# An audio tower on one core: the second attention rewritten from single heads to steps of a pair of heads

## The chip, the core and the metric

The kernel runs on one core of a Trainium2 chip (trn2). The core has four compute engines with instruction streams of their own: TensorE (PE in the rows), VectorE (DVE), ScalarE (ACT) and GpSimd (POOL), and SyncE (SP), which issues DMAs here. They meet only at semaphores. The metric is the device time of one execution in microseconds (us), lower is better.

## What is computed

Eight batches of 64x256 input become 256 tokens of 128 channels (a convolution with nine taps); everything is float32 but for the first attention's operands. Then four residual stages follow, with `ln` a layer norm without weights:

```python
h = tokens(x)                                     # 8 x 256 x 128
h = h + fourier_attention(ln(h))                  # 8 heads of 16: a product of sines, to the 4th power
h = h + top1_expert(ln(h))                        # 16 experts, one chosen for a whole batch
z = ln(h)
dots = einsum('bhqd,bhkd->bhqk', q(z), k(z)) * 64 ** -0.5       # 8 heads of 64
a = einsum('bhqk,bhkd->bhqd', softmax(dots), v(z))
h = h + einsum('bne,ce->bnc', heads_joined(a), Wo) + z          # the second attention
h = h + top2_experts(ln(h))                       # 8 experts of 128 -> 256 -> 128, all computed, weighted
```

## The kernel before

Tokens lie 128 to a tile of `h`, two tiles per batch, 16 in all. Each engine has its own block of code, and the order of its instructions is the order in which the code emits them.

**First attention.** 64 heads (8 batches by 8), each in two slots: `slot` index u runs from -4 to 127, then through 20 drain slots to 147. TensorE's `fill` (L1275) makes the arguments of the sines, `attend` (L1287) the weighted values. VectorE, ScalarE and GpSimd multiply and divide the sines; GpSimd's `quotient` (L444 to L479, `num_x` last) finishes a head some slots after its products. `side` puts small work of the batch ahead and the batch behind into a slot: layer norm (GpSimd's `layer_scale`, L397 to L410), projections, and the top-1 expert of the batch behind, in one PSUM bank, `SIDE`. The last batch's tail runs in the drain slots.

**Second attention.** It begins when `ffn_added` says that the last batch's expert is added (L1317). `ln_math` (VectorE) makes all batches' norms; `turn_norm1`, `project_in` (six matmuls per batch: L1336 for q and k, L1340 for v) prepare a batch. A batch then has 16 steps, one for a row tile u of 128 tokens and a head g. TensorE's `pe_batch` issues in a step: the logits of the next step (L1351, 64 rows of weights, 256 columns moving), the two transposes of this step's probabilities (L1358), the two value products of the step behind (L1369, `prob_t` as weights, 64 columns moving). Around them: VectorE takes row maxima (L988), ScalarE exponentials with row sums (L720), VectorE copies the transposed probabilities from PSUM (L994) and, once per row tile, divides the values by the row sums (`norm_o`). `turn_o1` transposes the joined heads (L1380), `project_out` (L1390, four matmuls) multiplies by `wo`, `add_wo` adds to `h`. The next batch's projections stand between the steps 5 to 10. Batches 1 to 6 run in a hardware loop (`Fori`).

**Experts.** After the last batch: norm of all 16 tiles (L774), their transposes (L1250), the router's logits (L1442) and the routing for all tiles on VectorE (L1056 to L1099), then 32 expert steps in a loop over four groups of four tiles: `hidden` (L1470), `rectify` (ScalarE, L755), `second` (L1479), the weighted sum on VectorE (L1124). One DMA of 1 MB writes `h` (L369).

## Time and profile before

| what | value |
|---|---|
| median of three runs | 1631.89 us (1629.59 to 1631.97) |
| the profiled execution | 1632.1 us, its span 1630.3 us |
| busy in the span | PE 1173.8, DVE 1255.2, ACT 1007.7, POOL 1042.7 us |
| first attention's slots | to about 1164 us |
| drain, last expert, first projections | 1164 to 1216 us |
| second attention's steps | 1216 to 1470 us |
| norm and routing | 1470 to 1503 us |
| experts | 1503 to 1625 us |

The span runs from the first to the last recorded instruction of that execution; 1.8 us of its time lie outside. Times in the rows below are us from the span's start. In a row of a timeline stand the start, the duration, the engine (SPq is SyncE's queue), the line, the operation and what it writes and reads, how many instructions the row joins, and in square brackets how long the engine had been idle before it and what ended that. A matmul's recorded duration overlaps the next one's, so costs on TensorE are differences of starts. A float32 matmul makes two records. `pair` is any PSUM bank, `num`, `den`, `eight` are buffers of the first attention that the second one uses again.

### The profile page before, as it was taken

To read this page: it belongs to the slowest core of one execution; us is meant where nothing else is said; L and a number is where in the kernel's file an instruction comes from. 1 tells how busy PE (TensorE), PEld (TensorE's weight loads), DVE (VectorE), ACT (ScalarE), POOL (GpSimd) and SP (SyncE) were. 2 spreads that over 40 slices of the span, in tenths; PEclk is the share of its full clock that TensorE was granted. 3 is DMA by queue.
4 is the path that set the end of the run, shared out by engine and by line. 5 is a ranking of instruction groups with operands and counts; after the bars stand their busy time and mean duration, and the time that the engine had idled before them with its cause. 6 is when DMAs were issued, how large, how long until landed. Compare 5 with 4: busy or idle time off the path is not lost.

```text
span 1630.3 us, 18750 instructions
## 1 busy us (share of the span) xinstructions
PE 1173.8 (72%) x5140; PEld 589.5 (36%) x5140; DVE 1255.2 (77%) x1690; ACT 1007.7 (62%) x1462; POOL 1042.7 (64%) x757
## 2 busy tenths in 40 slices
PE   4557666766766676676667666666459999996998
PEld 3113222322322232232223222222236666764776
DVE  0898999889889988988998899999524556554332
ACT  2777777677777777777776777777423333332332
POOL 3599999989989998998999899899900000000000
PEclk9999999999999999999999999999997999995999
DMA  2300000000000000000000000000000000000000
GB/s 65 92 18 15 8 6 22 15 6 18 16 8 5 22 15 6 15 17 8 6 19 15 6 15 18 7 8 0 2 2 1 1 0 0 0 1 1 1 0 26
DMA packets 29019, 20.66 MB, mean 13 GB/s; under 512 B 6524, under 2 KB 25574, under 8 KB 28934
## 3 DMA queue, kind: packets, MB, share of 16 engines
q1 hardware_dynamic: 28358, 19.43, 4.5%
q8 instruction: 33, 0.54, 0.1%
q14 instruction: 52, 0.43, 0.1%
q10 hardware_dynamic: 576, 0.26, 0.1%
HBM read 12.33 MB, written 7.34 MB: 12 GB/s over the span
## 4 chain that ended last, share of the span: by engine, by line
PE 43%; DVE 26%; issue 19%; ACT 6%; POOL 5%; SPq 1%; DMA 0%; DVEq 0%; ACTq 0%; POOLq 0%
DVE num L923 15%; PE pair L1275 10%; DVE rec_pair L937 5%; PE pair L1351 5%; PE pair L1479 4%; PE pair L1287 4%; PE pair L1470 3%; PE pair L1369 3%; PE pair L1358 3%; ACT den L629 2%; PE pair L1156 2%; PE pair L1336 2%; DVE den L930 2%; ACT pair L642 2%; PE pair L1390 1%
## 5 line engine op out<-in xcount | busy, mean ns | idle before, releaser
L1275 PE MATMUL pair<-q_op,k_op 10*128 10x512 bf16 x2048 | 534.4, 603 | 387.2 <-DVE num L923 312.7
L930 DVE SCALAR_TENSOR_TENSOR den<-pair,den 128x1024 f32<-128x1024 f32 x384 | 462.0, 1218 | 59.3 <-PE pair L1275 56.3
L642 ACT ACTIVATE pair<-pair 128x1024 f32<-128x1024 f32 x384 | 381.3, 1006 | 139.1 <-PE pair L1275 138.1
L923 DVE SCALAR_TENSOR_TENSOR num<-pair,num 128x1024 f32<-128x1024 f32 x384 | 443.2, 1200 | 25.5 <-ACT pair L642 25.5
L1275 PEld LDWEIGHTS pair<-q_op,k_op 10*128 10x128 bf16 x2048 | 97.3, 100 | 745.7 <-DVE num L923 429.0
L629 ACT ACTIVATE den<-pair 128x1024 f32<-128x1024 f32 x128 | 131.1, 1024 | 129.7 <-PE pair L1275 129.7
L466 POOL TENSOR_TENSOR eight<-eight 128x1024 f32<-128x1024 f32 x64 | 150.3, 2348 | 69.2 <-ACT eight L648 69.2
L444 POOL TENSOR_TENSOR eight<-den 128x1024 f32<-128x1024 f32 x64 | 150.8, 2357 | 9.4 <-DVE den L930 9.4
L444 POOL TENSOR_TENSOR eight<-num 128x1024 f32<-128x1024 f32 x64 | 154.4, 2413 | 2.0 <-DVE num L923 2.0
L475 POOL TENSOR_TENSOR eight<-eight 128x1024 f32<-128x1024 f32 x64 | 150.7, 2355 | 0.0
L1287 PEld LDWEIGHTS pair<-v_ext,weight 128*128 128x128 f32 x512 | 118.6, 322 | 73.4 <-issue 60.7
L636 ACT ACTIVATE num<-pair 128x1024 f32<-128x1024 f32 x128 | 131.1, 1024 | 18.7 <-PE pair L1275 10.7
L1287 PE MATMUL pair<-v_ext,weight 128*128 128x17 f32 x512 | 132.2, 380 | 12.0 <-ACT weight L661 12.0
L720 ACT ACTIVATE prob<-pair,neg_max 128x256 f32<-128x256 f32 x128 | 60.7, 474 | 129.0 <-DVE neg_max L988 128.5
L937 DVE RECIPROCAL rec_pair<-den_pair 128x128 f32<-128x128 f32 x128 | 120.7, 943 | 5.2 <-POOL den_pair L473 5.1
L988 DVE TENSOR_REDUCE neg_max<-pair 128x1 f32<-128x256 f32 x128 | 54.1, 423 | 89.5 <-PE pair L1351 88.8
L1124 DVE SCALAR_TENSOR_TENSOR h<-pair,eight,h 128x128 f32 (+1 forms) x128 | 36.3, 345 | 82.1 <-PE pair L1479 81.8
L755 ACT ACTIVATE hid<-pair,b_sb 128x512 f32<-128x512 f32 x64 | 44.0, 687 | 79.7 <-PE pair L1470 76.9
L1351 PE MATMUL pair<-num 64*128 64x256 f32 x256 | 92.1, 443 | 0.9 <-DVE den L984 0.9
L444 POOL TENSOR_TENSOR den_f<-eight 128x512 f32<-128x512 f32 x64 | 81.7, 1277 | 5.0
L451 POOL TENSOR_TENSOR ratio<-num_x,rec_pair 128x512 f32<-128x512 f32 x64 | 81.3, 1270 | 5.0
L479 POOL TENSOR_TENSOR num_x<-num_f,den_f 128x512 f32<-128x512 f32 x64 | 81.3, 1270 | 5.0
(190 smaller groups left out, 1667.3 us busy)
## 6 DMA issues: line engine op xcount, KB each, us to landing
k_op<-k_pieces SPq DMA_DIRECT2D x256, 12.0 KB
q_op<-q_pieces SPq DMA_DIRECT2D x256, 12.0 KB
q_pieces<-piece SPq DMA_DIRECT2D x48, 64.0 KB, 1.5
k_pieces<-piece SPq DMA_DIRECT2D x48, 64.0 KB, 1.6
xs<-in_x SPq DMA_DIRECT2D x16, 64.0 KB, 2.9
w_sb<-in_w SPq DMA_DIRECT2D x1, 1024.0 KB
out<-h SPq DMA_DIRECT2D x1, 1024.0 KB, 5.1
q_op<-in_q_rows SPq DMA_DIRECT2D x16, 40.0 KB
```

The source lines that it names most:

```text
L444: return nc.gpsimd.tensor_tensor(dst, src[:, :, 0:n], src[:, :, n:2 * n], ALU.mult)
L466: nc.gpsimd.tensor_tensor(den8, den8, scale_f, ALU.mult).then_inc(den_scaled, 1)
L475: nc.gpsimd.tensor_tensor(num8, num8, scale_f, ALU.mult).then_inc(num_scaled, 1)
L629: nc.scalar.activation(den[u // 2 % 2][:, u % 2, :], pair[PAIR["d0"]][:, :], ACT.Copy, scale=LANE_SCALE).then_inc(act_done["d0"], 1)
L636: nc.scalar.activation(num[u // 2 % 2][:, u % 2, :], pair[PAIR["n0"]][:, :], ACT.Sin).then_inc(act_done["n0"], 1)
L642: nc.scalar.activation(a[:, :], a[:, :], ACT.Sin).then_inc(act_done[c], 1)
L923: nc.vector.scalar_tensor_tensor(n, pair[PAIR[c]][:, :], scale, n, ALU.mult, ALU.mult).then_inc(taken[c], 1)
L930: nc.vector.scalar_tensor_tensor(d, pair[PAIR[c]][:, :], 1.0, d, ALU.mult, ALU.mult).then_inc(taken[c], 1)
L937: nc.vector.reciprocal(rec_pair[:, cols], den_pair[:, cols]).then_inc(rec_done, 1)
L1275: mm = nc.tensor.matmul(a[:, t * 512:(t + 1) * 512], k_op[j][r:r + ROWS, lane, par * P:(par + 1) * P], q_op[j][r:r + ROWS, :, lane, :], st ...
L1287: mm = nc.tensor.matmul(bank[ATTEND][:, t * (DH + 1):(t + 1) * (DH + 1)], weight4[i % 2][:, kt, t * P:(t + 1) * P], v_ext[:, i, kt, :], st ...
L1351: nc.tensor.matmul(bank[4 + m % 2][:, 0:L], q1[z][r:r + D1, g // 2, u * P:(u + 1) * P], k1[z][r:r + D1, g // 2, :], start=True, stop=True) ...
```

## The change

The loops are gone: all code is emitted unrolled as `tick(t)` for t = 0 to 63, 32 ticks for pairs of heads and 32 for the expert steps; ticks 0 to 19 are each followed by one of the drain slots, so the second attention's first ticks stand among the drain's instructions.

- **Batch 0** gets its norm and projections within the first attention, in slots 111 to 126 (`FIRST_IN` on TensorE, `layer_scale("at")` and `add_norm` on GpSimd, copies on ScalarE and VectorE).
- **A pair tick** takes both heads of a pair and both row tiles. Logits: four matmuls, head by head (e outside, u inside), each head in a bank of its own out of three. Exponentials: 4x256. The division by the row sums moves to the probabilities: `share_out` on GpSimd, 128x1024. Then eight transposes, copied by ScalarE (head 0) and VectorE (head 1); and four value products with v as weights (64 columns) and 256 columns moving, head e to output partitions 64e on, in bank `SIDE`. Values thus come out transposed, so `turn_o1` and its copy go; `keep_o1` copies 128x256.
- **Beside them** in a tick: one of transposing the next batch's norm, `project_out` (eight matmuls for a batch), router logits, or the transposes for the experts, all in `SIDE`, and projections in bank 3. Each batch's layer norms ("at", "mo") go to `layer_scale`, and routing is done per group of four tiles from tick 23 on.
- **Output**: four DMAs, one after each group.

TensorE, the middle of the second attention. Before, one step with the projection before and after it (L1336 and L1340 projections, L1351 logits, L1358 transposes, L1369 values):

```order
L1336 MATMUL pair<-norm_t,wk_sb 128x256 x2
L1351 MATMUL pair<-num 128x256
L1358 MATMUL pair<-ident,prob 128x128 x2
L1369 MATMUL pair<-den,prob_t 128x64 x2
L1340 MATMUL pair<-wv_sb,norm_t 128x512
```

Now, tick 4 and the start of the next (L1388 logits, L1198 transposes of the norm, L1308 projection of v, L1402 transposes, L1429 values, L1442 output projection):

```order
L1388 MATMUL pair<-prep 128x256 x4
L1198 MATMUL pair<-ident,nrm_at 128x128 x2
L1308 MATMUL pair<-wv_sb,at_t 128x512
L1402 MATMUL pair<-ident,num 128x128 x8
L1429 MATMUL pair<-den 64x256 x4
L1308 MATMUL pair<-wv_sb,at_t 128x512
L1388 MATMUL pair<-prep 128x256 x4
L1442 MATMUL pair<-wo_sb,eight 128x128 x8
```

Each kind comes once per pair, four or eight matmuls at a time, and the value products move 256 columns instead of 64.

TensorE, the hand-over between the attentions. Before, the last batch's expert (L1203 to L1216), then the second attention's start:

```order
L1172 MATMUL pair<-ident,nrm_ffn 128x128 x2
L1203 MATMUL pair<-gate_w_sb,tok_sum 1x16
L1212 MATMUL pair<-w_sel,nrm_t_ffn 128x128
L1213 MATMUL pair<-b_sel,ones 128x128
L1212 MATMUL pair<-w_sel,nrm_t_ffn 128x128
L1213 MATMUL pair<-b_sel,ones 128x128
L1216 MATMUL pair<-gate,ones 128x1
L1250 MATMUL pair<-ident,norm 128x128 x2
L1336 MATMUL pair<-norm_t,wq_sb 128x256 x4
L1336 MATMUL pair<-norm_t,wk_sb 128x256 x4
L1340 MATMUL pair<-wv_sb,norm_t 128x512 x2
L1351 MATMUL pair<-num 128x256 x2
```

Now the ticks 0 to 2 begin ahead of what is left of the drain (L1344 is `attend`, L1248 to L1252 the expert of the last batch but one):

```order
L1388 MATMUL pair<-prep 128x256 x4
L1198 MATMUL pair<-ident,nrm_at 128x128 x2
L1344 MATMUL pair<-v_ext,weight_1 128x17 x4
L1388 MATMUL pair<-prep 128x256 x4
L1248 MATMUL pair<-w_sel,nrm_t_ffn 128x128
L1249 MATMUL pair<-b_sel,ones 128x128
L1248 MATMUL pair<-w_sel,nrm_t_ffn 128x128
L1249 MATMUL pair<-b_sel,ones 128x128
L1252 MATMUL pair<-gate,ones 128x1
L1388 MATMUL pair<-prep 128x256 x4
L1304 MATMUL pair<-at_t,wq_sb 128x256 x2
L1402 MATMUL pair<-ident,den 128x128 x8
```

Three pairs' logits now stand ahead of the drain's end, and the first transposes wait for GpSimd. There, behind the last head's `quotient` (L419 to L454, as before), `share_out` (L469) comes next, then the norm's scale:

```order
L448 TENSOR_TENSOR den_pair<-head 128x256
L450 TENSOR_TENSOR eight<-eight 128x1024
L419 TENSOR_TENSOR head<-eight 128x512
L454 TENSOR_TENSOR head<-head 128x512
L469 TENSOR_TENSOR den<-den,row_rec 128x1024
L362 TENSOR_TENSOR lnw_at<-agg_at,eps_col 128x2
```

L454 is the last operation of `quotient` (`num_x`, L479 before). Nothing of the second attention stood on GpSimd before. The diff, cut:

```diff
+        prob = [t.rearrange("p (e u k) -> p e u k", e=2, u=2)
+                for t in (den[0][:, 1, :], num[1][:, 0, :], num[1][:, 1, :])]
+        prob_t = [den[1][:, z, :].rearrange("p (e n) -> p e n", e=2) for z in range(2)]
+        o1 = [eight[:, z].rearrange("p a (g t) -> p (a g) t", t=L) for z in range(2)]
+        route = eight[:, 2].rearrange("p a n -> p (a n)").rearrange("p (i t e) -> p i t e", i=8, t=NT)
...
+            def share_out(p):
+                pool.wait_ge(rec1_made, p + 1)
+                a = prob[p % 3].rearrange("p e u k -> p (e u) k")
+                nc.gpsimd.tensor_tensor(a, a, row_rec[:, p % 4, :].unsqueeze(2).to_broadcast([P, 4, L]),
+                                        ALU.mult).then_inc(p_norm, 1)
+            for t in range(NTICK):
+                if 0 <= t - 1 < NPAIR:
+                    share_out(t - 1)
+                if t == 3:
+                    ratios(NHEAD - 1)
+                if 2 <= t < NSLOT - NUNIT:
+                    side(NUNIT + t)
+                if t % 4 == 0 and 2 <= (t + 4) // 4 < B:
+                    add_norm((t + 4) // 4)
+                if t % 4 == 1 and 2 <= (t + 7) // 4 < B:
+                    layer_scale("at", (t + 7) // 4)
+                if t % 4 == 3 and 0 <= (t - 11) // 4 < B:
+                    layer_scale("mo", (t - 11) // 4)
...
+            def exponentials(p, e):
+                r = bank[(2 * p + e) % 3]
+                act.wait_ge(s_max, 2 * p + e + 1)
+                if e == 0:
+                    if p < 3:
+                        act.wait_ge(*((den8_done, NHEAD - 1) if p == 0 else (num8_done, NHEAD)))
+                    wait(act, pt_done, 2 * (p - 3) + 2)
+                for u in range(2):
+                    ex = nc.scalar.activation(prob[p % 3][:, e, u, :], r[:, u * L:(u + 1) * L], ACT.Exp,
+                                              bias=neg_max[:, p % 4, 2 * e + u:2 * e + u + 1],
+                                              accum_out=row_sum[:, p % 4, 2 * e + u:2 * e + u + 1])
+                ex.then_inc(s_exp, 1)
...
+            def maxima(p, e):
+                r = bank[(2 * p + e) % 3]
+                dve.wait_ge(s_done, 2 * p + e + 1)
+                nc.vector.tensor_reduce(neg_max[:, p % 4, 2 * e:2 * e + 2], r.rearrange("p (u k) -> p u k", u=2),
+                                        AX.X, ALU.max, negate=True).then_inc(s_max, 1)
+            def sum_reciprocals(p):
+                dve.wait_ge(s_exp, 2 * p + 2)
+                nc.vector.reciprocal(row_rec[:, p % 4, :], row_sum[:, p % 4, :]).then_inc(rec1_made, 1)
...
+            def keep_o1(p):
+                b, a = p // 4, p % 4
+                dve.wait_ge(pv_done, 2 * p + 2)
+                if p == 0:
+                    dve.wait_ge(num_f_done, NHEAD)
+                if p == 4:
+                    dve.wait_ge(den_f_done, NHEAD)
+                wait(dve, wo_done, b - 1)
+                nc.vector.tensor_copy(o1[b % 2][:, a, :], bank[SIDE][:, 0:L]).then_inc(o1_kept, 1)
...
+            FIRST_IN = {(116, 2): 0, (117, 2): 1, (118, 2): 2, (121, 2): 3, (122, 2): 4, (123, 2): 5}
...
+            def logits(p):
+                b, a = p // 4, p % 4
+                z = b % 2
+                pe.wait_ge(p_act, 3 * b + a // 2 + 1)
+                pe.wait_ge(p_dve, 3 * b + a // 2 + 1)
+                if p == 0:
+                    pe.wait_ge(taken["nB"], NUNIT)
+                if p == 1:
+                    pe.wait_ge(taken["nC"], NUNIT)
+                wait(pe, s_exp, 2 * p - 1)
+                for e in range(2):
+                    r = slice(D1 * e, D1 * e + D1)
+                    for u in range(2):
+                        mm = nc.tensor.matmul(bank[(2 * p + e) % 3][:, u * L:(u + 1) * L], q1[z][r, a, u * P:(u + 1) * P],
+                                              k1[z][r, a, :], start=True, stop=True)
+                        if u == 1:
+                            mm.then_inc(s_done, 1)
...
+            def turn_prob(p):
+                pe.wait_ge(p_norm, p + 1)
+                if p == 0:
+                    pe.wait_ge(taken["nA"], NUNIT)
+                for e in range(2):
+                    wait(pe, (pt_act, pt_dve)[e], p)
+                    for kt in range(2):
+                        for u in range(2):
+                            mm = nc.tensor.transpose(bank[4 + e][:, kt * L + u * P:kt * L + (u + 1) * P],
+                                                     prob[p % 3][:, e, u, kt * P:(kt + 1) * P], ident[:, :])
+                    mm.then_inc(pt_done, 1)
+            def values(p):
+                b, a = p // 4, p % 4
+                pe.wait_ge(p_act, 3 * b + 3)
+                pe.wait_ge(p_dve, 3 * b + 3)
+                pe.wait_ge(pt_act, p + 1)
+                pe.wait_ge(pt_dve, p + 1)
+                wait(pe, o1_kept, p)
+                if p == 0:
+                    pe.wait_ge(ffn_added, B - 1)
+                t = p + 3
+                if t % 4 == 0 and t // 4 + 1 < B:
+                    pe.wait_ge(nrm_t_made["at"], t // 4 + 2)
+                if t % 4 == 1:
+                    wait(pe, wo_added, (t - 5) // 4)
+                if t % 4 == 2:
+                    wait(pe, l_taken, (t - 14) // 4)
+                if t % 4 == 3:
+                    wait(pe, nrm_t_made["mo"], (t - 11) // 4)
+                for e in range(2):
+                    g = 2 * a + e
+                    for kt in range(2):
+                        mm = nc.tensor.matmul(bank[SIDE][D1 * e:D1 * e + D1, 0:L], v1[b % 2][:, kt, g * D1:(g + 1) * D1],
+                                              prob_t[p % 2][:, e, kt * L:(kt + 1) * L], start=(kt == 0), stop=(kt == 1))
+                        if kt == 1:
+                            mm.then_inc(pv_done, 1)
...
-            def pe_batch(b, z, first, last):
-                for m in range(16):
-                    if m + 1 < 16:
-                        logits(b, z, m + 1)
-                    elif not last:
-                        logits(b + 1, 1 - z, 0)
-                    turn_prob(b, m)
-                    if m:
-                        values(b, z, m - 1)
-                    elif not first:
...
+            def tick(t):
+                a, k = t % 4, t - NPAIR
+                if t < NPAIR:
+                    logits(t)
...
+                if a == 0 and nb < B:
+                    turn_batch("at", nb)
+                if a == 1 and 0 <= (t - 9) // 4 < B:
+                    project_out((t - 9) // 4)
+                if a == 2 and 0 <= (t - 18) // 4 < B:
+                    route_logits((t - 18) // 4)
+                if a == 3 and 0 <= (t - 15) // 4 < B:
+                    turn_batch("mo", (t - 15) // 4)
+                if a == 0 and 1 <= t // 4 < B:
+                    project_in(t // 4, 4)
+                if a == 2 and nb < B:
+                    project_in(nb, 0)
+                if a == 3 and nb < B:
+                    project_in(nb, 2)
+                if 0 <= t - 2 < NPAIR:
+                    turn_prob(t - 2)
+                if 0 <= t - 3 < NPAIR:
+                    values(t - 3)
+                if a == 0 and 1 <= t // 4 < B:
+                    project_in(t // 4, 5)
+                if a == 2 and nb < B:
+                    project_in(nb, 1)
+                if a == 3 and nb < B:
+                    project_in(nb, 3)
...
+                if k >= 0:
+                    second(k)
...
+            for u in range(-4, NUNIT):
+                slot(u)
+            for t in range(NTICK):
+                tick(t)
+                if NUNIT + t < NSLOT:
+                    slot(NUNIT + t)
...
-            sp.wait_ge(e_sum, 1)
-            sp.dma_start(out.rearrange("b (u p) c -> p (b u) c", p=P), h[:, :, :]).then_inc(out_done, 16)
-            sp.wait_ge(out_done, 16)
+            rows = out.rearrange("b (u p) c -> p (b u) c", p=P)
+            for g in range(NG):
+                sp.wait_ge(y_added, 4 * E1 * (g + 1))
+                sp.dma_start(rows[:, 4 * g:4 * g + 4, :], h[:, 4 * g:4 * g + 4, :]).then_inc(out_done, 16)
+            sp.wait_ge(out_done, 16 * NG)
```

## Rows read from the trace of the kernel before

**Rows 1.** The page's head.

```profile
span 1630.3 us, 18750 instructions
```

**Rows 2.** Stretches: length; busy (count) of PE, PEld, DVE, ACT, POOL; granted clock; DMA; GB/s.

```profile
1034.00:1164.00 130.00, 81.26 (x322) 30.16 (x320) 121.75 (x127) 94.62 (x115) 117.91 (x79) 1.00 0.02 4
1164.00:1216.00 52.00, 23.34 (x74) 16.50 (x76) 11.67 (x45) 13.02 (x25) 18.14 (x18) 1.00 0.00 1
1216.00:1242.00 26.00, 24.92 (x78) 16.39 (x76) 8.55 (x22) 6.22 (x21) 0.00 (x0) 0.54 0.00 1
1242.00:1470.00 228.00, 225.55 (x1286) 156.55 (x1284) 133.40 (x345) 89.72 (x280) 0.00 (x0) 1.00 0.00 0
1470.00:1503.00 33.00, 21.02 (x70) 15.04 (x71) 15.46 (x67) 9.22 (x23) 0.00 (x0) 0.56 0.00 0
1503.00:1625.00 122.00, 120.53 (x663) 86.21 (x663) 39.58 (x138) 42.61 (x62) 0.00 (x0) 0.98 0.00 1
```

**Rows 3.** Timeline, GpSimd, 1164 to 1216 (start, duration, line, tiles).

```profile
1177.87 1.26 POOL L479 TENSOR_TENSOR num_x<-num_f,den_f 128x512 f32<-128x512 f32 x1
...
1190.53 0.20 POOL L397 TENSOR_TENSOR lnw_ffn<-agg_ffn,eps_col 128x2 f32<-128x2 f32 x1 [10.06 <-DVE agg_ffn L794]
...
1192.86 0.22 POOL L410 TENSOR_SCALAR lnw_ffn<-lnw_ffn 128x2 f32<-128x2 f32 x1
```

**Rows 4.** Timeline, TensorE and VectorE, 1163 to 1216.

```profile
1181.94 1.89 PE L1287 MATMUL pair<-v_ext,weight 128*128 128x17 f32 x8 [5.12 <-ACT weight L661]
...
1202.43 0.48 DVE L862 SCALAR_TENSOR_TENSOR h<-pair,gate_col,h 128x256 f32<-128x256 f32 x1
...
1215.80 0.49 PE L1351 MATMUL pair<-num 64*128 64x256 f32 x2 [0.88 <-DVE den L984]
```

**Rows 5.** Timeline, TensorE: one step of the second attention at full clock.

```profile
1255.48 0.70 PE L1351 MATMUL pair<-num 64*128 64x256 f32 x2
1256.11 0.44 PE L1358 MATMUL pair<-ident,prob 128*128 128x128 f32 x2
1256.38 0.56 PE L1369 MATMUL pair<-den,prob_t 128*128 128x64 f32 x4
1256.87 0.48 PE L1351 MATMUL pair<-num 64*128 64x256 f32 x1
```

**Rows 6.** Timeline, TensorE: a projection between steps, and an output projection.

```profile
1242.92 1.08 PE L1336 MATMUL pair<-norm_t,wk_sb 128*128 128x256 f32 x4
1243.93 0.70 PE L1351 MATMUL pair<-num 64*128 64x256 f32 x2
...
1253.05 1.11 PE L1390 MATMUL pair<-wo_sb,eight 128*128 128x128 f32 x8
```

**Rows 7.** Timeline, TensorE: one expert step.

```profile
1508.85 1.88 PE L1470 MATMUL pair<-den,w_sb 128*128 x4
1510.57 1.95 PE L1479 MATMUL pair<-w_sb,hid 128*128 128x128 f32 x16
1512.35 1.88 PE L1470 MATMUL pair<-den,w_sb 128*128 x4
```

**Rows 8.** Timeline, TensorE: one step early in the second attention.

```profile
1223.62 1.22 PE L1351 MATMUL pair<-num 64*128 64x256 f32 x2
...
1226.13 1.22 PE L1351 MATMUL pair<-num 64*128 64x256 f32 x2
```

**Rows 9.** Timeline, TensorE: four products of the first attention.

```profile
1134.15 0.61 PE L1275 MATMUL pair<-q_op,k_op 10*128 10x512 bf16 x4
```

**Rows 10.** Groups of instructions, 1242 to 1470 (count, busy us, mean ns).

```profile
L994 DVE COPY prob_t<-pair 128x256 f32<-128x256 f32 x120 | 50.8, 424 | 1.4 <-PE pair L1358 0.8
L988 DVE TENSOR_REDUCE neg_max<-pair 128x1 f32<-128x256 f32 x119 | 50.4, 423 | 75.7 <-PE pair L1351 75.0 <-issue 0.2
```

**Rows 11.** The output's DMA: its row on the page, its issue in the timeline.

```profile
out<-h SPq DMA_DIRECT2D x1, 1024.0 KB, 5.1
...
1624.79 0.43 SPq L369 DMA_DIRECT2D out<-h  x1
```

More of the change, by code:

```diff
@@ L270, in wait, with late_ps @@
                 eng.wait_ge(s, value)
+        def late_ps(b):
+            return bank[SIDE if b < B - 1 else ATTEND]
         nW = [0, 0, 0]
@@ L440, in side @@
                         layer_scale("ffn", behind)
+                if u in (112, 124):
+                    layer_scale("at", u // 124)
+                if u in (114, 126):
+                    add_norm(u // 126)
             def fold(dst, src, n):
@@ L1145, in _ @@
+            for u in range(-4, NUNIT):
+                slot(u)
+            for t in range(NTICK):
+                tick(t)
+                if NUNIT + t < NSLOT:
+                    slot(NUNIT + t)
         @block.tensor
@@ L1215, in expert @@
                     pe.wait_ge(gate_made, b + 1)
-                    nc.tensor.matmul(bank[SIDE][:, L:L + 1], ones[0:1, :], gate0[:, b:b + 1],
+                    nc.tensor.matmul(late_ps(b)[:, L:L + 1], ones[0:1, :], gate0[:, b:b + 1],
                                      start=True, stop=True).then_inc(y_done, 1)
@@ L1290, in attend, with slot @@
                 mm.then_inc(av_done, 1)
-            for u in range(-4, NSLOT):
+            def slot(u):
                 this, nxt = 0 <= u < NUNIT, 0 <= u + 1 < NUNIT
@@ L1362, in values @@
-            def values(b, z, m):
-                u, g = m // 8, m % 8
-                o_ps = bank[7] if u == 0 else bank[0]
-                pe.wait_ge(pt_copied, b * 16 + (m + 1))
-                if g == 0:
-                    wait(pe, o_norm, b * 2 + (u - 1))
-                for a in range(2):
-                    mm = nc.tensor.matmul(o_ps[:, g * D1:(g + 1) * D1], prob_t[m % 2][:, a, :],
-                                          v1[z][:, a, g * D1:(g + 1) * D1], start=(a == 0), stop=(a == 1))
-                mm.then_inc(pv_done, 1)
@@ new lines, in project_out @@
+            def project_out(b):
+                pe.wait_ge(o1_kept, 4 * b + 4)
+                pe.wait_ge(o1_kept, min(4 * b + 6, NPAIR))
+                if b == B - 1:
+                    pe.wait_ge(nrm_t_made["mo"], B - 2)
+                for u in range(2):
+                    for a in range(4):
+                        mm = nc.tensor.matmul(bank[SIDE][:, u * C:(u + 1) * C], o1[b % 2][:, a, u * P:(u + 1) * P],
+                                              wo1_sb[:, a, :], start=(a == 0), stop=(a == 3))
+                mm.then_inc(wo_done, 1)
@@ L1451, in turn_weights, with route_logits @@
+            def route_logits(b):
+                pe.wait_ge(nrm_t_made["mo"], b + 1)
+                pe.wait_ge(o1_kept, min(4 * b + 15, NPAIR))
+                pe.wait_ge(wo_added, min(b + 3, B))
+                for u in range(2):
+                    mm = nc.tensor.matmul(bank[SIDE][:, u * E1:(u + 1) * E1],
+                                          all_t[:, b * L + u * P:b * L + (u + 1) * P], gate1_w_sb[:, :], start=True, stop=True)
+                mm.then_inc(l_done, 1)
             def turn_weights(g):
@@ L1473, in second, with hidden @@
-            def second(g, e):
-                pe.wait_ge(hid_ready, g * 16 + (2 * e + 3))
-                pe.wait_ge(y_taken, g * 32 + (NT + 4 * (e - 1) + 1))
+            def hidden(n):
+                g = n // (2 * E1)
+                if n == 0:
+                    pe.wait_ge(s_exp, 2 * NPAIR)
+                pe.wait_ge(nrm_t_made["mo"], 2 * g + 2)
+                wait(pe, hid_ready, n - 2)
+                m = n % (2 * E1)
+                nc.tensor.matmul(bank[n % 3][:, :], w1_sb[:, m // 2, m % 2 * P:(m % 2 + 1) * P],
+                                 all_t[:, g * 512:(g + 1) * 512], start=True, stop=True).then_inc(h_done, 1)
@@ L1482, in second @@
                 mm.then_inc(e_done, 1)
-            def experts(g, last):
-                for e in range(E1):
-                    if e + 1 < E1:
-                        hidden(g, e + 1)
-                    elif not last:
-                        hidden(g + 1, 0)
-                    if e == 6 and not last:
-                        biases(g + 1, 1)
-                    second(g, e)
-                    if not last:
-                        if e == 3:
-                            turn_weights(g + 1)
-                        if e >= 5:
-                            biases(g + 1, (0, 2, 3)[e - 5])
```

762 lines of the change are left out of this document (333 added, 429 removed).

## The prediction

> **What bounds the kernel now.** Read the stretches first. In the first attention TensorE is busy 81 of 130 us, while VectorE has 122 and GpSimd 118 [rows 2]: that part is paced by the element-wise engines, and the change leaves its products alone. Then the picture turns. From 1164 to 1216 no engine is busy for half of the time (TensorE 23 of 52): the tail of the last heads and the last expert is a chain of waits. From 1216 on TensorE is the bound: 25 of 26, 226 of 228, after a gap of 33 us 121 of 122 us, with VectorE at 133 of 228 in the middle [rows 2]. So the price of the second attention and of the experts is read from TensorE's starts, and that of the hand-over from GpSimd's chain.
>
> **A head's step, before.** Logits start at 1255.48, transposes at 1256.11, values at 1256.38, the next logits at 1256.87 [rows 5]: .63 + .27 + .49 = 1.39 us. Four such steps are what a pair tick now does: 5.56 us.
>
> **A pair tick's attention, after.** A pass of 256 columns is what counts. From the first to the second matmul of an expert step 1.72 us pass for 4x512 columns, eight passes [rows 7]: .215 us each. A float32 matmul of 256 columns is two such records. Logits: the single matmul of before took .63 where its two passes are .43, so .20 goes where 64-row weights follow 128-row ones [rows 5]. Four matmuls in a row pay that once: .20 + 8 x .215 = 1.92 us. Between the two heads the row group changes; products of the first attention on other row groups do run at once, four of 512 columns in .61 us [rows 9], so I let one pass overlap: 1.71. Issued head by head only that border can overlap. Transposes: eight for four heads' worth at the old price would be 4 x .27 = 1.08; that contains the change-over to the next kind, and I take .94, between four times .215 and 1.08. Values: the same 256 columns now stream past 64-column weights, .20 + 8 x .215 = 1.92, where 4 x .49 = 1.96 stood. Sum 4.57 against 5.56 us; 32 ticks 146, less the first three logits, which run inside the drain (5): 141 us.
>
> The row of the logits is where a rule can be weighed. The rows show .20 beyond two passes when the row tiling changes [rows 5]. The Trainium skill, "TensorEngine Tiling (Array Packing)", section Tiling Modes, Key Properties, says that a switch of mode needs a drain and that tiles run independently of one another. The .20 agrees. If column groups of the value products overlapped as well at the border of the heads, values would take 1.71 and 32 ticks 7 us less; I keep that for the low end.
>
> **What else TensorE does in the ticks.** Projections: 1242.92 to 1243.93 is 1.01 us for four passes [rows 6], with the change to 64 rows at its end; .93 without. Batches 1 to 7, six each, one of them inside the drain: 41 x .93 = 38. Output projections, two groups of four per batch at 1.11 [rows 6]: 16 x 1.11 = 18. `turn_o1` is gone. Transposes of norms, 14 pairs, at .27 rounded up to .3: 4. Router logits and weight transposes, eight at about .5, an estimate from two transposes and a border: 4. Together 205 us. The drain slots' own products between the ticks: 6 (`attend` took 1.89 for eight [rows 4]; three heads, and the last batches' projection and expert in about the same).
>
> **The hand-over.** This is the largest term. Before, the first steps' logits start at 1215.80 [rows 4], because the last expert (added at 1202.43 [rows 4]), the norm and the projections must end first. Now batch 0 is ready in the slots, and TensorE goes on as soon as the first `share_out` is there. That stands on GpSimd behind the last head's `num_x`, which ends at 1177.87 + 1.26 = 1179.1 [rows 3]. GpSimd gets two `layer_scale` of 2.55 (1190.53 to 1193.08 [rows 3]) and two `add_norm` (128x256, about .7, a little over half of `num_x` [rows 3]) in the slots; it idles 12 of 130 us there [rows 2], so I count the second pair alone, 3.3. VectorE gets three copies of 512 elements (.42 for 256 [rows 10], at most .85) and eight small statistics and drops fourteen; TensorE six projections in the idle third. For all that 2 us, bounds -2 and 10: little, since the paced engine's sum hardly changes; much, if a copy stands ahead of a product that is waited for. `share_out` is 128x1024: an operation of 128x512 is 1.26 [rows 3], twice that at most 2.5, I take 2.35. So TensorE resumes at 1179.1 + 3.3 + 2 + 2.4 = 1186.8, 29 us ahead of 1215.8.
>
> **The clock.** The granted clock is .54 from 1216 to 1242, after a stretch in which TensorE worked less than half of the time, and 1.00 then: 1.2 and 2.4 GHz [rows 2]. A step takes 2.51 us there (1223.62 to 1226.13 [rows 8]) instead of 1.39. Before, 25 us passed at the low level and gave 11 of them away, and the gap from 1470 to 1503 (.56) the same again. After the change the low level comes again as TensorE idles at the drain, and some ticks there wait for GpSimd anyway: 7 us, bounds 0 and 45.
>
> **The gap before the experts** goes: norms and routing stand in the ticks, the transposes are counted above, the last batch's routing is covered by expert steps of the groups ahead. That was 33 us [rows 2]. Experts: a step is 1.72 + 1.78 = 3.50 [rows 7]; 32 make 112, and before they took 122 us with biases, weights and borders; I take 120. What is late there is the last group's routing at most.
>
> **Waits in a tick.** All of `SIDE`'s users follow each other: norm or output projection, its consumer, values, `keep_o1`. VectorE has two maxima and a copy of 512 each (at most .85, [rows 10]), `keep_o1` .42, reciprocals, sometimes an addition: 3 to 4.4 us a tick. ScalarE has four exponentials and a copy, GpSimd 2.4 and at times 2.55. TensorE's tick is 4.57 us and a 29th of the other work (38 + 18 + 4 + 4, less what falls after the pairs), about 6.6 us. All have slack; 5 us for single meetings, bounds 0 and 45 (1.5 a tick).
>
> **End.** VectorE's last addition 1.2. The DMA of 1 MB took 5.1 [rows 11]; now 256 KB remain after the last group, between 0 and 5.1, nearer the middle: 3.3.
>
> **The sum.** 1186.8 + 205 + 6 + 7 + 5 + 120 + 1.2 + 3.3 = 1534.3 us of span, and 1.8 outside it (1632.1 against 1630.3 [rows 1]): 1536 us. The profiled execution lies .2 above the median of the runs shown, 1631.89, so no correction is due: 96 us less, 5.9%.
>
> **Rivals.**
> *The tick is bound by its chain, not by TensorE.* `SIDE` has to be emptied between two users; values wait for the consumer of what stood there, and ScalarE and VectorE may be in the middle of exponentials and maxima. For it: one bank for four users in every tick. Against: the sums of the engines stay under 4.5 of 6.6 us. With 1.5 us a tick, about one exponential pair or two copies: 29 x 1.5 - 5 = +39, 1575 us. A page bears on it: the Trainium skill, "TensorEngine Tiling (Array Packing)", Performance Considerations, PSUM Bottleneck, warns that evacuating PSUM can become the limit of packed matmuls. The trace of before doesn't show it: VectorE has 133 of 228 us there [rows 2].
>
> *The drain doesn't overlap.* If a wait puts the first transposes behind the last expert's addition (1202.43 + .48 [rows 4]), TensorE resumes 16 to 17 us later: 1553 us. For it: the same engines run drain and ticks in one order. Against: only GpSimd's `quotient` stands ahead of `share_out` in the order.
>
> *The low clock stays: slower.* One mechanism: the ticks have waits between logits, transposes and values, and TensorE, no longer packed to 226 of 228 us, is kept at 1.2 GHz. A step is then 2.51/1.39 = 1.8 times as long [rows 5, 8]; 211 us of ticks and drain become 380, +168, 1704 us. It is slower than before once the low level lasts for more than 96/(6.6 x .8) = 18 ticks beyond those counted. For it: four stretches at .54 to .56 after idle time [rows 2]. Against: with 6.6 us of products in every tick the share of busy time stays as high as in the experts (121 of 122), where it is .98.
>
> *The change does not do what it says* is small: the order shows the new forms.
>
> **How the numbers follow.** The forecast with its own bounds .64; chain-bound ticks .15; no overlap .13; low clock .06; faster than the bounds allow .02. Low end: no low clock (-7), no waits (-5), column overlap (-7), expert borders gone (-8), -2 in the slots and -7 from projections and output projections at pass prices (.86 for .93, .86 for 1.11): 1500. High end: chain-bound ticks, 1575, with 10 us more in the slots and a few more at the low clock: 1590. 1700 is left out. Within .2% (3.3 us, about what a measurement of this kernel can tell from no change) lies almost nothing: .02; slower .06; faster .92.
>
> **What would show it.** In the profile after: the first transposes (L1402) at 1187, value products at 8 passes of .215 and no logits step of over 2 us at full clock; ticks of 6 to 7 us with TensorE busy for over nine tenths; no stretch without TensorE before the experts; expert steps of 3.50; the last DMA under 4 us. I am wrong if TensorE idles over 1 us a tick behind copies from `SIDE` or behind `share_out`, if the transposes start after 1200, or if the granted clock stays near .5 past 1230.

## The result, and the profile after

The changed kernel takes 1492.17 us (median of four runs, 1489.54 to 1493.49) against 1631.93 of the kernel before beside it: a ratio of .9155, 95% interval .9129 to .918. That is 140 us less where 96 were forecast, and it lies below the range of 1500 to 1590.

First the page's head and TensorE's line; then the stretches, in the columns of [rows 2]:

```profile
span 1491.7 us, 17307 instructions
...
PE 1072.2 (72%) x4820; PEld 516.8 (35%) x4820; DVE 1209.6 (81%) x1560; ACT 1004.6 (67%) x1499; POOL 1140.9 (76%) x925
```

```profile
1034.00:1164.00 130.00, 88.89 (x334) 33.77 (x334) 121.08 (x123) 95.76 (x120) 116.85 (x90) 1.00 0.01 4
1182.00:1200.00 18.00, 13.24 (x53) 10.22 (x53) 4.84 (x10) 7.82 (x24) 11.54 (x15) 0.62 0.01 1
1216.00:1242.00 26.00, 26.00 (x171) 18.10 (x171) 16.37 (x42) 15.72 (x54) 13.41 (x22) 1.00 0.01 2
1378.00:1487.00 109.00, 106.71 (x609) 76.70 (x608) 40.86 (x163) 37.97 (x60) 2.06 (x8) 1.00 0.03 8
```

Against [rows 2]: the first attention is paced as before (VectorE 121 of 130, GpSimd 117). The half-empty 52 us behind it, the 26 us at the low clock and the gap of 33 us before the experts are gone; TensorE is nearly full, at the full clock, from about 1200 to the end.

The hand-over, TensorE's timeline. L1388 are the logits of tick 2, L1304 is a projection, L1402 the transposes of pair 0, in brackets the wait ahead of it:

```profile
1177.38 2.09 PE L1388 MATMUL pair<-prep 64*128 64x256 f32 x8
1179.40 2.00 PE L1304 MATMUL pair<-at_t,wq_sb 128*128 128x256 f32 x4
1186.76 1.97 PE L1402 MATMUL pair<-ident,den 128*128 128x128 f32 x8 [5.36 <-POOL den L469]
```

and GpSimd's, in which L454 is the end of the last head and L469 the first `share_out`:

```profile
1183.59 1.26 POOL L454 TENSOR_TENSOR head<-head 128x512 f32<-128x512 f32 x1
1184.81 1.90 POOL L469 TENSOR_TENSOR den<-den,row_rec 128x1024 f32<-128x1024 f32 x1
```

TensorE resumes at 1186.76, forecast 1186.8, where the logits of before began at 1215.80 [rows 4]. The last `num_x` ends at 1184.9 instead of 1179.1: 5.7 us for what was added to the slots, forecast 5.3. GpSimd's second `layer_scale` and `add_norm` take 3.3 of that (1140.14 to 1142.68, and .71 at 1157.98), as counted; where the rest came from is open. So the hand-over was right to a tenth, and all of the miss lies behind it.

Now one tick at full clock (L1388 logits, L1402 transposes, L1429 values, L1304 projections):

```profile
1236.46 1.14 PE L1388 MATMUL pair<-prep 64*128 64x256 f32 x8
1237.54 1.13 PE L1304 MATMUL pair<-at_t,wq_sb 128*128 128x256 f32 x4
1238.50 1.04 PE L1402 MATMUL pair<-ident,den 128*128 128x128 f32 x8
1239.47 1.09 PE L1429 MATMUL pair<-den,v 128*64 128x256 f32 x8
1240.53 1.10 PE L1304 MATMUL pair<-at_t,wk_sb 128*128 128x256 f32 x4
1241.56 0.49 PE L1388 MATMUL pair<-num 64*128 64x256 f32 x2
```

From start to start: logits 1.08 us, forecast 1.71; transposes .97, forecast .94; values 1.06 here and 1.02 in most ticks, forecast 1.92. Eight records in a row take 1.07 = .20 + 4 x .215: the time of one head, although both are there. The starts of single records in the trace, in ns from the first of their group, say how:

```
logits of 1236.46:   0  13  320  333  536  549  751  765
values of 1239.47:   0  13  266  280  482  496  698  711
```

They come in couples 13 to 14 ns apart, in all 32 ticks. The trace doesn't name the head of a record, but each head's last logits matmul raises a semaphore, and head 1's comes only .06 us behind head 0's (1237.61 and 1237.67). So the two heads run side by side from the first record to the last, one in rows 0 to 63, one in rows 64 to 127 (values: output columns), although the code issues all of head 0 ahead of head 1.

What TensorE still waited for from 1186 to the end (line, releaser, us, times, the longest):

```profile
PE pair L1402 <- POOL den L469: 5.4, 1, 5.4
PE pair L1482 <- ACT hid L737: 4.1, 4, 1.1
PE pair L1198 <- issue: 2.1, 3, 0.7
PE pair L1198 <- DVE eight L1015: 0.6, 1, 0.6
```

The first is the hand-over, the second stands in the expert ticks; neither is a wait on `SIDE` of the size that the chain-bound rival wanted. The end: the output's row on the page and the issue of its last DMA.

```profile
out<-h SPq DMA_DIRECT2D x4, 256.0 KB, 2.3
...
1489.00 0.37 SPq L334 DMA_DIRECT2D out<-h  x1
```

256 KB land in 2.3 us, 1 MB took 5.1 [rows 11].

### The profile page after: what moved, and what is told of

It reads as the page before. It is cut to its first block, busy times and chain, and to the rows that moved or that the text cites. A ratio compares the mean times of both kernels' runs of the same rounds, so it can differ in the third digit from the quotient of the medians.

```text
span 1491.7 us, 17307 instructions
## 1 busy us (share of the span) xinstructions
PE 1072.2 (72%) x4820; PEld 516.8 (35%) x4820; DVE 1209.6 (81%) x1560; ACT 1004.6 (67%) x1499; POOL 1140.9 (76%) x925
## 4 chain that ended last, share of the span: by engine, by line
PE 39%; DVE 27%; issue 20%; ACT 7%; POOL 6%; SPq 1%; DVEq 0%; DMA 0%; POOLq 0%; ACTq 0%
DVE num L949 17%; PE pair L1332 11%; DVE rec_pair L963 6%; PE pair L1494 4%; PE pair L1482 4%; PE pair L1344 4%; PE pair L1174 3%; ACT den L647 2%; DVE den L956 2%; PE pair L1304 2%; PE pair L1429 2%; PE pair L1388 2%; PE pair L1402 2%; ACT pair L660 2%; POOL eight L441 1%
## 5 line engine op out<-in xcount | busy, mean ns | idle before, releaser
L956 DVE SCALAR_TENSOR_TENSOR den<-pair,den 128x1024 f32<-128x1024 f32 x384 | 461.2, 1216 | 59.3 <-PE pair L1332 56.6
L441 POOL TENSOR_TENSOR eight<-eight 128x1024 f32<-128x1024 f32 x64 | 150.3, 2349 | 68.7 <-ACT eight L666 68.5
L419 POOL TENSOR_TENSOR head<-eight 128x512 f32<-128x512 f32 x128 | 162.9, 1273 | 10.0
L419 POOL TENSOR_TENSOR eight<-den 128x1024 f32<-128x1024 f32 x64 | 150.9, 2358 | 9.4 <-DVE den L956 9.4
L419 POOL TENSOR_TENSOR eight<-num 128x1024 f32<-128x1024 f32 x64 | 154.4, 2412 | 1.8 <-DVE num L949 1.8
L450 POOL TENSOR_TENSOR eight<-eight 128x1024 f32<-128x1024 f32 x64 | 150.7, 2355 | 0.0
L1344 PEld LDWEIGHTS pair<-v_ext,weight 128*128 128x128 f32 x512 | 118.1, 320 | 61.4 <-issue 61.2
L1344 PE MATMUL pair<-v_ext,weight 128*128 128x17 f32 x512 | 130.9, 378 | 0.0
L1107 DVE SCALAR_TENSOR_TENSOR h<-pair,eight,h 128x128 f32<-128x128 f32 x128 | 36.0, 344 | 74.9 <-PE pair L1494 74.9
L454 POOL TENSOR_TENSOR head<-head 128x512 f32<-128x512 f32 x64 | 81.3, 1270 | 5.0
L426 POOL TENSOR_TENSOR head<-head,rec_pair 128x512 f32<-128x512 f32 x64 | 81.3, 1271 | 4.9
L469 POOL TENSOR_TENSOR num<-num,row_rec 128x1024 f32<-128x1024 f32 x21 | 39.8, 1895 | 48.3 <-DVE row_rec L996 48.3
L666 ACT ACTIVATE eight<-eight,recip_col 128x1024 uint32<-128x1024 int32 x64 | 73.0, 1140 | 0.0
L1482 PE MATMUL pair<-head,w_sb 128*128 128x512 f32 x128 | 63.2, 604 | 4.1 <-ACT hid L737 4.1
```

The source lines that it names most:

```text
L419: return nc.gpsimd.tensor_tensor(dst, src[:, :, 0:n], src[:, :, n:2 * n], ALU.mult)
L441: nc.gpsimd.tensor_tensor(den8, den8, scale_f, ALU.mult).then_inc(den_scaled, 1)
L450: nc.gpsimd.tensor_tensor(num8, num8, scale_f, ALU.mult).then_inc(num_scaled, 1)
L956: nc.vector.scalar_tensor_tensor(d, pair[PAIR[c]][:, :], 1.0, d, ALU.mult, ALU.mult).then_inc(taken[c], 1)
L1344: mm = nc.tensor.matmul(bank[ATTEND][:, t * (DH + 1):(t + 1) * (DH + 1)], weight4[i % 2][:, kt, t * P:(t + 1) * P], v_ext[:, i, kt, :], st ...
L1482: nc.tensor.matmul(bank[n % 3][:, :], w1_sb[:, m // 2, m % 2 * P:(m % 2 + 1) * P], all_t[:, g * 512:(g + 1) * 512], start=True, stop=True) ...
```

## Experiments

Two questions were open. Do the two heads of a pair run at once because of the row and column groups, or are such matmuls cheap by themselves? And why does the order of issue, which the forecast took for decisive, not matter? Then one that tests the hand-over, three that go at the waits that are left, and both orders of issue once more. Line numbers in the rows are each kernel's own.

### e1: alternate issue

```diff
-                for e in range(2):
-                    r = slice(D1 * e, D1 * e + D1)
-                    for u in range(2):
+                for u in range(2):
+                    for e in range(2):
+                        r = slice(D1 * e, D1 * e + D1)
```

(and `kt` outside `e` in the value products).

> Edit: the four logits matmuls and the four value products of a pair are issued alternately, head 0, head 1, head 0, head 1. Theory G (two heads lie on different row groups, or column groups, and run at once whatever the order of issue): 1492 us, within 3; logits 1.07 us and values 1.02 us per tick as in the changed kernel. Rival O (head by head leaves a serial part that alternation takes away, or the reverse): some tenths of a us per tick, 5 to 20 us of difference in either direction.

Measured: 1489.73 us (1488.8 to 1492.76). The tick:

```profile
1235.92 1.14 PE L1388 MATMUL pair<-prep 64*128 64x256 f32 x8
1236.99 1.13 PE L1304 MATMUL pair<-at_t,wq_sb 128*128 128x256 f32 x4
...
1238.92 1.08 PE L1429 MATMUL pair<-den,v 128*64 128x256 f32 x8
1239.99 1.10 PE L1304 MATMUL pair<-at_t,wk_sb 128*128 128x256 f32 x4
```

1.07 and 1.07, no difference; the couples now start 6 to 7 ns apart. The median is 2.4 us lower; as the runs overlap, both orders were measured again on one chip (e10, e11 below).

### e2: both heads in the same rows; e3: both in the same columns

```diff
-                    r = slice(D1 * e, D1 * e + D1)
+                    r = slice(0, D1)
```

> Edit: the logits of both heads read rows 0 to 63, so that head 1's logits are those of head 0 (part of the computation is left out). Theory G (the saving comes from two row groups at work at once): logits cost .20 + 8 x .215 = 1.92 us instead of 1.07, +.85 in 32 ticks, +27 us: 1519. Rival C (a 64-row matmul is just cheap when several follow each other): logits stay at 1.07, 1492 us.

```diff
-                        mm = nc.tensor.matmul(bank[SIDE][D1 * e:D1 * e + D1, 0:L], ...
+                        mm = nc.tensor.matmul(bank[SIDE][0:D1, 0:L], ...
```

> Edit: the value products of both heads write output partitions 0 to 63 (head 0's values are overwritten, the other half is left over). Theory G: values cost .20 + 8 x .215 = 1.92 us instead of 1.02, +.9 in 32 ticks, +29 us: 1521. Rival C (products with 64 weight columns are cheap in themselves): values stay at 1.02, 1492 us.

Measured: 1512.17 us (1510.97 to 1514.27) and 1516.71 us (1515.36 to 1517.97). The logits of e2, then the values of e3, each with what follows:

```profile
1240.58 1.99 PE L1388 MATMUL pair<-prep 64*128 64x256 f32 x8
1242.50 1.13 PE L1304 MATMUL pair<-at_t,wq_sb 128*128 128x256 f32 x4
```

```profile
1242.14 1.94 PE L1429 MATMUL pair<-den,v 128*64 128x256 f32 x8
1244.01 1.13 PE L1304 MATMUL pair<-at_t,wk_sb 128*128 128x256 f32 x4
```

1.92 and 1.87 us: eight passes one behind the other. Rival C falls in both. In e2 the shapes and the banks are the same and only the group of rows differs, so theory G holds for the logits; the two heads' semaphores now come .86 us apart instead of .06. In e3 both heads also write to the same place in PSUM, so that run doesn't tell the group of columns from the shared place.

The times follow. In e3's trace the values take 59.8 us in all, 26.9 more than in e10 below, whose clock takes the same course (one rise, at 1190); waits of 1.0 behind them go, and the spans lie 25.9 apart (the medians of e3 and of the changed kernel 24.5). In e2 the logits behind the hand-over take 55.7 us instead of 33.0, and the 3.9 us that TensorE waited behind them in the changed kernel (table below) are filled: the medians lie 20 apart. Its expectation had counted 32 ticks, but the first three logits run inside the drain.

### e4 and e5: each logits matmul twice, by head and alternately

```diff
-                    for u in range(2):
+                    for n in range(4):
+                        u = n % 2
...
-                        if u == 1:
+                        if n == 3:
```

(e5: the loop over n outside the one over e.)

> Edit: each logits matmul is issued twice, still head by head: four of head 0, then four of head 1 (the same results). Theory G with a far look-ahead: both heads still run at once, eight passes of .215 more per two heads side by side: +.86 in 32 ticks, +27 us: 1519. Rival D (head 1 can start beside head 0 only where few matmuls of head 0 stand ahead of it): the heads run partly one after the other, logits up to .20 + 16 x .215 = 3.6, between +40 and +80 us: 1532 to 1572.

> Edit: each logits matmul is issued twice as in the run before, but alternately, head 0, head 1 and so on. Theory D (TensorE starts a matmul of the other head only a few ahead in the order; four of a head were within that, eight were not): with alternation the partner is always next, logits .20 + 8 x .215 = 1.93 us instead of 2.89, so +.86 on 32 ticks over the changed kernel: 1519 us. Rival (repeated writes to the same bank, not the order, made the doubled matmuls serial): 2.89 us stay, 1541 us.

Measured: e4 1541.19 us (1540.97 to 1541.44), e5 1512.68 us (1510.21 to 1513.32). The same sixteen records, first by head, then alternately:

```profile
1243.66 2.96 PE L1389 MATMUL pair<-prep 64*128 64x256 f32 x16
1246.55 0.70 PE L1304 MATMUL pair<-at_t,wq_sb 128*128 128x256 f32 x2
```

```profile
1254.52 2.00 PE L1389 MATMUL pair<-num 64*128 64x256 f32 x16
1256.45 2.05 PE L1443 MATMUL pair<-wo_sb,eight 128*128 128x128 f32 x16
```

2.89 us against 1.93. So order does matter once a head has eight records instead of four. The starts in e4 tell where it begins, in ns from the first (1236.89). They part into two rows by their steps of 216 ns, and the heads' semaphores, .97 us apart, bear that out:

```
head 0:    0  320  536  752  968 1184 1399 1615
head 1:                      974 1294 1509 1725 1941 2157 2373 2589
```

Head 1's first starts 6 ns behind head 0's fifth, when three of head 0 have yet to start. In the changed kernel it starts 13 ns behind head 0's first, when again three have yet to start. Both traces fit a TensorE that passes over three waiting records for one that finds its rows free; with four records per head that is just enough. They fit as well one that hands out records in order and lets up to three wait at each group of rows; no run tells the two apart, and none tries eight records per head on columns. e5 misses its time for the same reasons as e2 (20.5 instead of 27).

### e6: the whole drain ahead of tick 2

```diff
                 tick(t)
-                if NUNIT + t < NSLOT:
-                    slot(NUNIT + t)
+                if t == 0:
+                    slot(NUNIT)
+                if t == 1:
+                    for u in range(NUNIT + 1, NSLOT):
+                        slot(u)
```

> Edit: on all engines the drain slots 129 to 147 follow tick 1 at once, ahead of tick 2, so that nothing of tick 2 and later lies among them. Theory of the forecast's hand-over term (TensorE resumes when the first share_out is done, and the overlap with the last expert's chain is worth what that chain is longer): the drain ends about 24 us behind the last num_x (1184.9 + 24 = 1209), the transposes of pair 0 start there instead of at 1186.8, less 6 to 8 us of drain products that no longer stand in the ticks: +14 to +18, 1506 to 1510 us. Rival (the ticks would have been waiting for the drain's engines anyway): within 4 us of 1492.

Measured: 1510.01 us (1509.83 to 1510.43). TensorE:

```profile
1208.93 0.42 PE L1258 MATMUL pair<-gate,ones 1*128 1x1 f32 x2
1209.28 2.09 PE L1394 MATMUL pair<-prep 64*128 64x256 f32 x8
1211.30 2.02 PE L1310 MATMUL pair<-at_t,wq_sb 128*128 128x256 f32 x4
1213.16 1.04 PE L1408 MATMUL pair<-ident,den 128*128 128x128 f32 x8
```

The drain ends at 1209 and the transposes start at 1213.2 instead of 1186.8, 26.4 us later; 18 us of that reach the end, as the drain's products no longer stand in the ticks and the low clock is gone behind them. The overlap of drain and ticks is real and worth that much.

### e7, e8, e9: the remaining waits

e7 moves pair 0's `share_out` into the last head's `quotient`; e8 adds ScalarE's order in the expert ticks; e9 moves pair 1's `share_out` too.

```diff
+                if i == NHEAD - 1:
+                    share_out(0)
                 pool.wait_ge(num8_done, i + 1)
                 nc.gpsimd.tensor_tensor(num8, num8, scale_f, ALU.mult).then_inc(num_scaled, 1)
+                if i == NHEAD - 1:
+                    share_out(1)
...
-                    for n in range(2):
-                        rectify(2 * (t - NPAIR) + n)
+                    rectify(2 * (t - NPAIR))
+                    if a == 3 and 0 <= (t - 15) // 4 < B:
+                        keep_turned("mo", (t - 15) // 4)
+                    rectify(2 * (t - NPAIR) + 1)
```

> Edit: GpSimd does pair 0's share_out within the last head's quotient, behind den_pair (at 1179.9 instead of 1184.8); the rest of the quotient comes 1.9 us later. Theory (the 5.4 us in which TensorE waits for share_out at 1181.4 are a loss of their own): the transposes start at about 1181.9, 4 to 5 us earlier, the next share_out at 1191.05 is just in time: 1487.5 us. Rival (the next waits take it over, of pair 1's share_out or of the last head's ratio): 1491 to 1492 us.

> Edit: as the run before, and in the expert ticks ScalarE copies the transposed norm behind the first rectify of the tick instead of ahead of it; TensorE waited 1.14 us for that rectify in three ticks. Theory: 3 x 1.14 = 3.4 us more, 1484 us. Rival (the copy is late for the router then, and TensorE waits there instead): as the run before, 1487.5 us.

> Edit: both edits of the run e8, and GpSimd does pair 1's share_out too within the last head's quotient, behind the scaling of the numerator and ahead of the norm's scale. In e7 and e8 TensorE waited 3.8 to 3.9 us for it at 1186.8 and fell to the low clock behind that. Theory: the wait goes (-3.9) and with it part of the low clock's loss (-1 to -2): 1481 to 1483 us. Rival (the last head's numerator, 1.9 us later again, holds up keep_o1 or the drain's tail): 1485 to 1488 us.

Measured: e7 1489.18 us (1488.78 to 1490.39), e8 1486.81 (1485.63 to 1486.92), e9 1486.09 (1485.55 to 1487.28; ratio to before .9109, interval .9095 to .9123). TensorE in e7:

```profile
1181.43 1.77 PE L1404 MATMUL pair<-ident,den 128*128 128x128 f32 x8 [0.28 <-POOL den L433]
...
1190.79 1.97 PE L1404 MATMUL pair<-ident,num 128*128 128x128 f32 x8 [3.80 <-POOL num L433]
```

The first transposes start 5.3 us earlier as meant, but the second pair's then wait 3.8 us for its `share_out`, which GpSimd does at 1188.9, behind the norm's scale: 3 us are left of 5 in the medians, and some runs of e7 and of the changed kernel lie on each other. In e8's trace the three waits of 1.14 are gone, with .4 of new ones; its median is 2.4 lower, somewhat less than its 3.4. In e9 the wait has moved again (TensorE, then ScalarE):

```profile
1187.85 1.09 PE L1435 MATMUL pair<-den,v 128*64 128x256 f32 x8
1193.26 2.04 PE L1310 MATMUL pair<-at_t,wk_sb 128*128 128x256 f32 x4 [4.32 <-ACT num L627]
...
1190.84 0.88 ACT L519 ACTIVATE nrm_at<-h,lnw_at 128x128 f32<-128x128 f32 x2 [6.59 <-POOL lnw_at L375]
```

A projection waits 4.3 us for a copy (ScalarE, L627) that stands behind the batch's normalise (L519), and that one waits for the norm's scale on GpSimd, which ends at 1190.8. Until then GpSimd works without a pause, so putting its operations in another order mostly chooses who waits for it. e9 is not faster than e8 by more than their runs scatter; the rival of its expectation has the time right, with ScalarE's queue in place of `keep_o1`. e8 and e9 beat both kernels.

### e10 and e11: both orders of issue on one chip

> No edit: the changed kernel again, beside the two others of this call. 1489 to 1494 us, as before.

> The edit of e1 (alternate issue of a pair's logits and value products) again, on the same chip as the unchanged order. Theory G (four records of a head are within TensorE's look-ahead, so the order of issue changes nothing): within 1.5 us of the run e10. Rival O: 2.4 us faster than it, as the medians of e1 and of the changed kernel stood.

Measured: 1491.76 us (1489.44 to 1492.12) head by head, 1491.62 us (1489.11 to 1492.13) alternately. The .14 us between them is far under the scatter of either: theory G. Both orders, in e1 as well, have runs near 1489.5 and runs near 1492, and the 2.4 us of e1 lie within that. Traces in which the clock takes the same course differ by .3 us (spans of e10 and e11, 1487.7 and 1487.3) and .7 (the changed kernel and e1, 1491.7 and 1491.0).

The profiled execution of e10 took 1489.44, that of the changed kernel 1493.49. Their stretches behind the hand-over, first e10 with its rows, then the changed kernel's logits and projection a tick later:

```profile
1182.00:1200.00 18.00, 13.54 (x78) 10.29 (x80) 7.67 (x14) 9.26 (x30) 12.59 (x15) 1.00 0.00 1
...
1186.32 1.97 PE L1402 MATMUL pair<-ident,den 128*128 128x128 f32 x8 [5.28 <-POOL den L469]
1188.09 1.92 PE L1304 MATMUL pair<-at_t,wk_sb 128*128 128x256 f32 x4
1189.79 1.15 PE L1344 MATMUL pair<-v_ext,weight 128*128 128x17 f32 x8
1190.87 1.14 PE L1388 MATMUL pair<-prep 64*128 64x256 f32 x8
1191.94 1.13 PE L1304 MATMUL pair<-at_t,wq_sb 128*128 128x256 f32 x4
```

```profile
1191.88 2.09 PE L1388 MATMUL pair<-prep 64*128 64x256 f32 x8
1193.90 2.07 PE L1304 MATMUL pair<-at_t,wq_sb 128*128 128x256 f32 x4
```

The view gives a granted clock of 1.00 for e10's stretch and .62 for the changed kernel's, with the same kernel and the same wait of 5.3 us ahead. The rows say more. e10's transposes take 1.77 us from start to start, where the full clock needs .97: both executions resume at the low level (1.2 GHz). In e10 it ends at about 1190, where the logits take 1.07; in the other the logits at 1191.88 still take 2.02. The trace's record of the clock begins with its first rise, at 1190.2 in e10 and at 1181.2 in the changed kernel, and the view counts what lies ahead of that as 1.00. In the changed kernel the clock falls again at 1184.6, while TensorE waits, and rises at 1198.3. Some eight us more at the low level, where a record takes twice its time, fit the 4.0 us between the two spans. Whether the same parts the runs near 1489.5 from those near 1492 is not shown: the mean granted clocks on record don't part them (1.00 in e10's at 1489.44 and in that at 1492.12).

## Why the prediction was wrong

The sign was right and the size too small: 44 us of 140 were missing. The terms of the sum, beside the changed kernel's trace from 1186.76 to the end: differences of starts summed by kind, less TensorE's idle time in them, which is the row of waits. The measured terms add up to the span of 1491.7.

| term | forecast us | measured us |
|---|---|---|
| TensorE resumes at | 1186.8 | 1186.8 |
| logits, 29 ticks | 49.6 | 33.0 |
| transposes, 32 | 30.1 | 32.8 |
| values, 32 | 61.4 | 33.2 |
| projections, 41 | 38 | 41.6 |
| output projections | 18 | 14.8 |
| norm's transposes, router, weights | 8 | 7.9 |
| drain's products | 6 | 6.7 |
| low clock | 7 | 5.4, in the rows above |
| waits | 5 | 8.9 |
| experts | 120 | 122.2 |
| end, from TensorE's last matmul | 4.5 | 3.9 |

**The step that failed** is the one under "A pair tick's attention": "Issued head by head only that border can overlap". One pass was taken off the logits and none off the values. What ran was full overlap in both: .20 + 4 x .215 where .20 + 7 x .215 and .20 + 8 x .215 stood, .64 and .90 us too much per tick, 17 and 28 us in the table. e2 shows that the group does it for rows, and e3 agrees for columns; e4 and e5 show why the order did no harm: four records of a head are few enough, eight are not. Half of the evidence lay in the quoted row: four products on different rows ran in the time of one [rows 9]. But those stood next to each other in the order, so that no row of before showed what head by head would cost; the forecast put that in without one.

The rule that was weighed, in the Trainium skill, "TensorEngine Tiling (Array Packing)", section Tiling Modes, Key Properties, that tiles run independently, agrees with e2 and e3: 1.92 us in one row group and 1.07 in two, 1.87 us in one column group and 1.02 in two. Followed for both kinds, it would have put the sum at 1534 - 19 - 29 = 1486, within 6 us of the span of 1491.7. The forecast allowed one pass of four of it for the logits, and for the values one pass at the low end alone.

**The range** failed with it. The low end took its -7 for column overlap as a bound where the bound was -29, and for the logits nothing beyond the one pass already in the sum.

**The hand-over** held: resume within .1 us, additions to the slots 5.7 for 5.3, with two errors of half a us that cancel (`share_out` 1.90 for 2.35), so the tenth is luck. e6 shows that the overlap is worth 18 us. The rival that it should not come had 16 to 17, near by chance: it let TensorE resume at 1202.9, where e6 resumes at 1213.2 and gets 8.6 us back.

**The clock** came out near its term: 5.4 us, an estimate from the rows between 1186.76 and 1198.3 against the same kinds at the full clock, where 7 stood. The forecast let the low level come with TensorE's idle time in the drain. The rows show it earlier: eight records of logits take 2.02 us at 1166.66 and at 1177.38, before the long wait, though the view's clock reads 1.00 there. The slower rival found nothing to stand on: from 1200 on the clock is full, with TensorE at 26.0 of 26 us; the "four stretches" that it names are two in [rows 2].

**The chain-bound tick** did not come. Behind logits TensorE waited 3.9 us in all and in the expert ticks 3.4, together 8.9 with small ones, instead of 39 more. With the sum 44 lower, ticks of about 5.4 us (26 of them from 1206.2 to 1346.9) instead of 6.6 still have room for VectorE's 16.4 of 26 us.

**Smaller sizes.** A projection takes .97 rather than .93 at the full clock, an output projection .93 per group rather than 1.11. The 1.11 was a row's recorded duration, which overlaps the next matmul; from start to start that row takes 1.04:

```profile
1253.05 1.11 PE L1390 MATMUL pair<-wo_sb,eight 128*128 128x128 f32 x8
1254.09 0.70 PE L1351 MATMUL pair<-num 64*128 64x256 f32 x2
```

## What to carry to other kernels

Cost small-row or small-column matmuls by the group they occupy, not by their number: here two that lay on different row or column groups took the time of one. Order of issue matters only once more than a few of one group stand ahead of the other; here four records were harmless and eight (tried on rows alone) cost a us per tick. Where an early stage hands over to a later one, add up the engine that both wait for; reordering its queue moved most of the wait here instead of taking it away. And price the low clock by what matmuls cost in the rows, not by the view's clock alone.

## What was not expected of the hardware

- TensorE starts a record on free rows although three others that stand ahead of it in the order have yet to start: 13 ns behind head 0's first record in the changed kernel, 6 ns behind its fifth in e4.
- `share_out`, which multiplies 128x1024 elements by a column per row tile and head, took 1.90 us on GpSimd; other operations of 128x1024 elements take 2.35 in the same trace (L441, L450).
- The view's granted clock can read 1.00 where the matmuls run at the low level: it is 1.00 in the changed kernel from 1160 to 1181, where eight records of logits take 2.02 us, and 1.07 later on.

```profile
1160.00:1181.00 21.00, 14.79 (x54) 9.81 (x54) 12.05 (x25) 11.40 (x28) 20.40 (x14) 1.00 0.01 3
```

- The same kernel's TensorE left the low level for good at 1198.3 in one execution and at 1190.2 in another, with waits of 5.4 and 5.3 us ahead; the spans lie 4.0 us apart. What decides between them is open.
